# Interleaving the rows of the stacked K and Q operands in a cross-attention and mixture-of-experts kernel

## The chip, the cores and the metric

One core of one Trainium2 chip runs the whole program in one launch. The metric is the device time of one execution in microseconds (us). TensorE is the matrix engine (its two clock levels are 1.2 and 2.4 GHz), VectorE, ScalarE and GpSimd do the elementwise work (DVE, ACT and POOL in the rows), and SyncE (SP) only issues DMAs.

## The reference

The input is x, 4 batches of 512 tokens of 256 numbers, and a context of the same shape. Layer 1 is a cross-attention of 16 heads of 16 numbers. What matters, cut from the reference:

```python
kp = k @ Wk.T + bk                      # k: the context
qp = q @ Wq.T + bq                      # q: layernorm(x)
att = softmax(einsum('bhqd,bhkd->bhqk', qh, kh) / sqrt(16))
y = einsum('bhqk,bhkd->bhqd', att, vh)  # v: the context, unprojected
x = x + (y @ Wc.T + bc)
x = x + ffn(layernorm(x))               # 32 experts, top 4, and a shared expert
```

The output is x, 4 x 512 x 256 in float32.

## The kernel before

**The attention part** takes the first 342 us or so. Its work is cut into 256 units: batch b, a group of four heads, a tile of 128 queries or keys, one head. A hand-written order, `stage_plan`, puts extra stages between the units at numbered slots: the K and Q projections of a batch (each in two halves, c = 0 and 1), transposes, normalisations, routing.

**Three-part operands.** K and Q are projected in float32. Each half is written out by ScalarE (L832, L833), split into three bfloat16 parts by VectorE or GpSimd (L409 to L411) and stored to the HBM tensor `parts` by a DMA of SyncE (`store_parts`, L477). Two buffers, `full` and `part`, hold two projections; ScalarE may write the next but one only when the store of the one in its buffer has landed. From `parts` the operands of the score matmul come back into SBUF: for each head an operand has 96 rows, six blocks of sixteen (the sixteen numbers of the head), and the block i holds part `Q_PART[i]` of Q, or `K_PART[i]` of K. One matmul over the 96 rows then sums the six products of parts that make up a float32 product.

```python
Q_PART = (0, 0, 1, 0, 2, 1)
K_PART = (0, 1, 0, 2, 0, 1)
BLOCKS = len(Q_PART)
SHIFT_ROW = BLOCKS * HD      # 96
```

The operand tensors `qs` and `ks` have two buffers each, so that batch b + 1 is filled while batch b is used. Rows 96 to 98 of `qs` take three parts of minus the row maximum (`mrow`, written by `shift_rows`, L506), and the same rows of `ks` hold ones.

**How the blocks are written.** One DMA writes one block of sixteen partitions. For batch 0, `stack_half` (L486) issues six DMAs of 128 KB for each of the four halves: 16 rows, 8 heads, 512 tokens, in pieces of 1 KB. For batches 1 to 3, `stack_block` (L499) issues twelve DMAs of 256 KB, six of K and six of Q, with 16 heads. SyncE issues all these DMAs, the stores of parts, the `mrow` rows, the loads of the context and those of the shared expert's weights (`sg`, `su`, `sd`) in one written order; an entry that waits holds back all behind it.

**What TensorE does in a unit:** `m_bank` (L678) is the score tile with queries as partitions, 27 units ahead, of which VectorE takes the row maxima (L1253); the maxima of a group are split, transposed by TensorE (L612, "MR"), copied to `mrow` (L1153) and sent by DMA to rows 96 to 98; `s_bank` (L666) is the score tile with keys as partitions and the maxima subtracted, over 99 rows; ScalarE takes its exponential (L864); `o_bank` (L692) multiplies that with the values. TensorE waits for the stacked operands of batch 0's first and second half (`opnd_first`), those of each later batch (`opnd`), and for each group's `mrow` rows (`shift`). Its instruction stream is in order, so a wait at one of these holds back everything behind it.

**The rest:** from about 342 us the expert weights are loaded into the memory that the operands used, the shared expert runs, the tokens are scattered to expert rows, and 96 tiles of 128 rows go through their experts; the last stage sums each token's four rows. It begins when the last `o_bank` matmul is done.

Of the kernel before, what the change touches and what calls it, by code (L numbers as in the profile page):

```python
# [37 lines left out]
H, HD = 16, 16  # L38
C = D // P
# [11 lines left out]
BLOCKS = len(Q_PART)  # L51
SHIFT_ROW = BLOCKS * HD
# [132 lines left out]
def build(nc, x, ctxn, ctxT, wkT, wqT, wcT, bk, bq, bc, rwT, rb, sgT, suT, sdT, wall, out):  # L185
# [4 lines left out]
    with ExitStack() as ctx:  # L190
# [206 lines left out]
        def projection_no(b, name, c):  # L397

            return 4 * b + ((name == "Q") + 2 * c if b == 0 else 2 * (name == "Q") + c)
# [41 lines left out]
        def _(sp):  # L441
# [38 lines left out]
            def stack_half(b, name, c):  # L480

                n = projection_no(b, name, c)
                sp.wait_ge(parts_out[n % 2], 16 * (n // 2 + 1))
                dst, which = (qs[b % 2], Q_PART) if name == "Q" else (ks[b % 2], K_PART)
                for i, s in enumerate(which):
                    sp.dma_start(dst[i * HD:(i + 1) * HD, c * H // C:(c + 1) * H // C, :],  # L486
                                 parts_d[b, int(name == "Q"), s, c * P:(c + 1) * P].rearrange("(h d) t -> d h t", d=HD))\
                        .then_inc(opnd_first[c], 16)

            def stack_block(b, name, i):  # L490

                if i == 0:
                    n = projection_no(b, name, 1)
                    sp.wait_ge(parts_out[1 - n % 2], 8 * (n + 1))
                    sp.wait_ge(parts_out[n % 2], 16 * (n // 2 + 1))
                    if b >= 2:
                        sp.wait_ge(s_full, UNITS * BG * (b - 1))
                dst, which = (qs[b % 2], Q_PART) if name == "Q" else (ks[b % 2], K_PART)
                sp.dma_start(dst[i * HD:(i + 1) * HD, :, :],  # L499
                             parts_d[b, int(name == "Q"), which[i]].rearrange("(h d) t -> d h t", d=HD))\  # L500
                    .then_inc(opnd[b % 2], 16)

# [5 lines left out]
            for s in slots():  # L508
                for name, *arg in STAGES_AT.get(s, ()):
                    if name in ("K", "Q"):  # L510
                        b, c = arg
                        store_parts(b, name, c)
                        if (name, c) == ("K", 1) and b + 1 < B:
                            load_ctx(b + 1)
                        if b == 0:
                            stack_half(b, name, c)
                            if (name, c) == ("K", 1):
                                load_values(1)
                    if name == "MR":
                        shift_rows(*arg)  # L520
# [24 lines left out]
                if 1 <= b + 1 < B and (b or u):  # L545
                    block, odd = divmod(u - STACK_FROM, STACK_GAP)
                    if 0 <= block < 2 * BLOCKS and not odd:
                        stack_block(b + 1, "KQ"[block // BLOCKS], block % BLOCKS)
# [880 lines left out]
```

## Time and profile before

| what | us |
|---|---|
| median of 3 runs | 628.46 |
| lowest, highest | 624.8, 630.4 |
| the profiled execution's own time | 630.41 |
| span of the profiled execution | 628.6 |

The profile is of one execution, whose own time lies 1.8 us above its span (what lies around the first and last instruction) and 2.0 us above the median of the runs. Busy time and waits are read per engine; a wait is put down to the instruction or DMA that released it. Times in the rows count from the start of the span. PEclk is the mean granted clock of TensorE as a share of 2.4 GHz, so 0.50 is the lower level. DMA share is the mean busy share of the 16 DMA engines; where transfers overlap it can pass 1.

### The profile page before, as it was taken

The page shows a single profiled execution, that of the slowest core. Times are in us where ns is not written, and L with a number is a line of the kernel's source. Part 1 is how long each engine was busy: PE and PEld are TensorE (multiplying, and loading weights), DVE is VectorE, ACT ScalarE, POOL GpSimd, SP SyncE. Part 2 cuts the span into 40 slices and gives each one's busy share as a digit, 9 for nine tenths or more (in the row PEclk, how much of TensorE's full clock was granted, in tenths as well). Part 3 has the DMA queues.
Part 4 walks back from the last instruction along what each step waited for, and adds up shares of the span by engine and source line. Part 5 has one row for each costly group of instructions (what it writes and reads, how often), then busy time and mean ns, then how long its engine had stood idle before and what let it go on. Part 6 is the DMA issues. An engine that isn't in the chain of part 4 may idle for free. (4 is left out here: it accounts for less than half of the span.)

```text
span 628.6 us, 11216 instructions
## 1 busy us (share of the span) xinstructions
PE 527.1 (84%) x2875; PEld 298.5 (47%) x2876; DVE 389.8 (62%) x1239; ACT 311.3 (50%) x641; POOL 288.4 (46%) x385
## 2 busy tenths in 40 slices
PE   2656969998898797979989898989989998999990
PEld 1222223333343242422423564568878887888650
DVE  2446877768669875797655247245555555555486
ACT  1311746675565563645576130146766777667200
POOL 4615350162612644204161067616666666666462
PEclk8768998999999997998999999989999999999996
DMA  9797593039800498101002995935544555444592
GB/s 216 167 195 152 133 119 36 28 113 141 91 2 28 111 224 131 55 2 62 28 29 78 439 379 178 302 106 150 154 154 146 153 156 154 150 154 132 210 413 92
DMA packets 59511, 90.55 MB, mean 144 GB/s; under 512 B 7479, under 2 KB 50263, under 8 KB 58967
## 3 DMA queue, kind: packets, MB, share of 16 engines
q1 hardware_dynamic: 49494, 66.69, 43.7%
q0 software_dynamic: 7680, 21.37, 9.8%
q10 hardware_dynamic: 2304, 2.10, 1.0%
q8 instruction: 15, 0.25, 0.2%
q14 instruction: 18, 0.14, 0.1%
HBM read 55.56 MB, written 34.28 MB: 143 GB/s over the span
## 5 line engine op out<-in xcount | busy, mean ns | idle before, releaser
L1253 DVE TENSOR_REDUCE mx<-m_bank 128x1 f32<-128x512 f32 x256 | 167.4, 684 | 72.7 <-PE m_bank L678 70.9
L864 ACT ACTIVATE weights<-s_bank 128x512 f32<-128x512 f32 x256 | 141.9, 604 | 103.4 <-PE s_bank L666 102.8
L678 PE MATMUL m_bank<-weights 96*128 96x512 bf16 x256 | 100.9, 402 | 16.8 <-DMA weights<-parts 9.9
L1072 POOL DMA_INDIRECT choice_rows<-late,dest_k x96 | 94.1, 981 | 35.3 <-POOL dest_k L1064 24.6
L666 PE MATMUL s_bank<-weights 99*128 99x512 bf16 x256 | 98.9, 394 | 9.7 <-DMA weights<-mrow 8.6
L784 PE MATMUL m_bank<-late,early 128*128 128x128 f32 x768 | 103.0, 278 | 0.0
L784 PEld LDWEIGHTS m_bank<-late,early 128*128 128x128 f32 x768 | 94.8, 194 | 0.3 <-ACT early L895 0.2
L1033 POOL DMA_INDIRECT slot_rows<-xrow,slot_i x64 | 62.4, 975 | 51.2 <-DVEq L1241 31.6
L692 PE MATMUL o_bank<-weights 128*32 128x512 f32 x512 | 72.5, 640 | 0.0
L1370 DVE TENSOR_TENSOR late<-m_bank,late 128x128 f32<-128x128 f32 x96 | 28.0, 292 | 57.5 <-ACT late L906 57.5
L666 PEld LDWEIGHTS s_bank<-weights 99*128 99x128 bf16 x256 | 25.4, 100 | 72.3 <-ACT weights L864 30.9
L895 ACT COPY early<-weights 128x512 f32 x96 | 58.5, 609 | 1.8 <-DVE early L1341 1.3
L409 POOL TENSOR_TENSOR early<-early 128x512 f32<-128x512 f32 x12 | 14.4, 1197 | 86.5 <-ACT early L833 86.5
L776 PE MATMUL s_bank<-ident,late 128*128 128x128 f32 x192 | 38.2, 281 | 17.7 <-issue 14.8
L678 PEld LDWEIGHTS m_bank<-weights 96*128 96x128 bf16 x256 | 25.7, 101 | 53.1 <-DVE mx L1253 21.9
L882 ACT ACTIVATE early<-s_bank 128x512 f32<-128x512 f32 x16 | 9.6, 597 | 73.8 <-PE m_bank L727 73.8
L1008 POOL TENSOR_SCALAR rstd<-mv 128x4 f32<-128x4 f32 x8 | 1.9, 233 | 95.6 <-DVE mv L1141 95.6
L1359 DVE COPY late<-s_bank 128x256 f32<-128x256 f32 x96 | 40.2, 419 | 8.3 <-PE s_bank L776 8.3
L601 PE MATMUL misc<-early,late 128*128 128x512 f32 x64 | 36.3, 696 | 10.5 <-DMA early<-in_ctxT 6.1
L776 PEld LDWEIGHTS s_bank<-ident,late 128*128 128x128 f32 x192 | 25.2, 142 | 34.9 <-issue 24.0
L906 ACT ACTIVATE late<-m_bank 128x128 f32<-128x128 f32 x96 | 26.6, 278 | 23.6 <-PE m_bank L784 23.1
L1341 DVE TENSOR_TENSOR early<-m_bank,early 128x512 f32<-128x512 f32 x16 | 11.0, 689 | 43.4 <-ACT early L882 37.3
(159 smaller groups left out, 767.8 us busy)
## 6 DMA issues: line engine op xcount, KB each, us to landing
late<-slot_rows SPq DMA_DIRECT2D x96, 134.0 KB, 2.1
weights<-in_wall SPq DMA_DIRECT2D x4, 3072.0 KB, 21.4
weights<-parts SPq DMA_DIRECT2D x36, 256.0 KB, 10.8
weights<-choice_rows SPq DMA_DIRECT2D x16, 512.0 KB, 10.2
parts<-early SPq DMA_DIRECT2D x16, 384.0 KB, 2.9
slot_rows<-zeros SPq DMA_DIRECT2D x33, 134.0 KB, 3.3
weights<-parts SPq DMA_DIRECT2D x24, 128.0 KB, 4.6
early<-in_ctxT SPq DMA_DIRECT2D x4, 512.0 KB, 5.6
```

Source lines behind the costliest of these rows:

```text
L601: mm = pe.matmul(misc[:, :], w[:, i, c * P:(c + 1) * P], act[:, i, :], start=i == 0, stop=i == C - 1)
L666: pe.matmul(s_bank[s % S_BANKS][:, :], ks[b % 2][0:ROWS, h, t * P:(t + 1) * P], qs[b % 2][0:ROWS, h, :], start=True, stop=True).then_inc(s ...
L678: pe.matmul(m_bank[n % M_BANKS][:, :], qs[b % 2][0:SHIFT_ROW, h, t * P:(t + 1) * P], ks[b % 2][0:SHIFT_ROW, h, :], start=True, stop=True). ...
L692: mm = pe.matmul(o_bank[0][32 * j:32 * (j + 1), :], vaug[b % 2][:, t, h + j, :], expo[(first + j) % P_RING], start=t == 0, stop=t == QT - 1)
L776: mm = pe.transpose(s_bank[r % 2][:, i * P:(i + 1) * P], xg[:, r, i * P:(i + 1) * P], ident[:, :])
L784: mm = pe.matmul(m_bank[q][:, a * P:(a + 1) * P], gate_up[q][:, 2 * i + a, :], xT[q][:, i, :], start=i == 0, stop=i == C - 1)
L864: act.activation(expo[s % P_RING], s_bank[s % S_BANKS][:, :], ACT.Exp, scale=SCALE).then_inc(exp_done, 1)
L895: act.copy(gate_up[r % 2], weights[:, bass.ds(w, 2 * C * EH)].rearrange("p (c n) -> p c n", c=2 * C))\
L1033: pool.indirect_dma_start(slot_rows, bass.IndirectOffsetOnAxis(ap=slot_i[:, n:n + 1], axis=0), xrow[:, t, :], None).then_inc(scattered, 16)
L1072: pool.indirect_dma_start(choice_rows, bass.IndirectOffsetOnAxis(ap=dest_k[r][:, 0:1], axis=0), yo[:, r, :], None).then_inc(z_out[r], 16)
L1253: dve.tensor_reduce(mx[:, g % 2, t * GH + j:t * GH + j + 1], m_bank[n % M_BANKS][:, :], AX.X, ALU.max, negate=True).then_inc(m_done, 1)
L1359: dve.tensor_copy(xT[r % 2], s_bank[r % 2][:, 0:D].rearrange("p (c t) -> p c t", c=C)).then_inc(x_rdy, 1)
```

## The change

Two DMA destinations change. In `stack_half` and `stack_block` the sixteen rows of block i go to partitions i, i + 6, i + 12 and so on up to i + 90 instead of 16 i to 16 i + 15. K and Q are changed alike, so a matmul over the 96 rows sums the same products in another order. The sources, the sizes, the 1 KB pieces, the semaphores, the rows 96 to 98 and the order of instructions on every engine stay as they are; nothing is added, removed or moved.

```diff
@@ stack_half
-    sp.dma_start(dst[i * HD:(i + 1) * HD, c * H // C:(c + 1) * H // C, :],
+    sp.dma_start(dst[i:SHIFT_ROW:BLOCKS, c * H // C:(c + 1) * H // C, :],
                  parts_d[b, int(name == "Q"), s, c * P:(c + 1) * P].rearrange("(h d) t -> d h t", d=HD))\
         .then_inc(opnd_first[c], 16)
@@ stack_block
-    sp.dma_start(dst[i * HD:(i + 1) * HD, :, :],
+    sp.dma_start(dst[i:SHIFT_ROW:BLOCKS, :, :],
                  parts_d[b, int(name == "Q"), which[i]].rearrange("(h d) t -> d h t", d=HD))\
         .then_inc(opnd[b % 2], 16)
```

## Rows read from the trace of the kernel before

**Rows 1.** Busy time of TensorE over the span, from the page

```profile
PE 527.1 (84%) x2875; PEld 298.5 (47%) x2876; DVE 389.8 (62%) x1239; ACT 311.3 (50%) x641; POOL 288.4 (46%) x385
```

**Rows 2.** Waits of TensorE, 0 to 345 us: in total, times, longest

```profile
PE m_bank L678 <- DMA weights<-parts: 9.9, 3, 7.9
PE s_bank L666 <- DMA weights<-mrow: 8.6, 3, 4.6
...
PE misc L612 <- ACT early L833: 3.4, 1, 3.4
```

**Rows 3.** Windows: span, length, PE, PEld, DVE, ACT, POOL busy, PEclk, DMA share, GB/s

```profile
14.50:15.00 0.50, 0.00 (x0) 0.00 (x0) 0.50 (x3) 0.00 (x0) 0.00 (x0) 0.50 1.10 348
24.00:26.00 2.00, 1.98 (x4) 0.67 (x4) 1.93 (x3) 0.00 (x0) 1.89 (x3) 1.00 1.15 132
80.00:82.00 2.00, 2.00 (x16) 0.79 (x15) 1.97 (x7) 1.29 (x3) 0.00 (x0) 1.00 1.15 120
```

**Rows 4.** SyncE's queue in order of time: start, length, engine, line, what

```profile
6.92 4.31 SPq L453 DMA_DIRECT2D xres<-in_x  x3
...
26.11 0.38 SPq L477 DMA_DIRECT2D parts<-early  x1
29.53 2.67 SPq L486 DMA_DIRECT2D weights<-parts  x6
...
48.13 2.69 SPq L486 DMA_DIRECT2D weights<-parts  x6
50.86 2.16 SPq L477 DMA_DIRECT2D parts<-early  x2
```

**Rows 5.** All engines in order of time, 37 to 62 us, bracket: idle before

```profile
37.26 0.61 PE L678 MATMUL m_bank<-weights 96*128 96x512 bf16 x1 [7.94 <-DMA weights<-parts]
...
54.67 0.18 DVE L1116 TENSOR_TENSOR msplit<-mres,msplit 128x16 bf16<-128x16 f32 x1
...
57.05 0.69 ACT L832 ACTIVATE early<-misc,bq_s 128x512 f32<-128x512 f32 x1 [7.57 <-DMA parts<-early]
...
58.37 0.59 PE L612 MATMUL misc<-identb,msplit 128*12 128x128 bf16 x4 [3.37 <-ACT early L833]
```

**Rows 6.** DMA issues by line: count, KB each, us to landing

```profile
parts<-early SPq DMA_DIRECT2D x16, 384.0 KB, 2.9
```

**Rows 7.** SyncE's queue later in the attention part and at its end

```profile
74.75 4.79 SPq L499 DMA_DIRECT2D weights<-parts  x7
87.16 0.73 SPq L506 DMA_DIRECT2D weights<-mrow  x1
...
235.24 0.72 SPq L506 DMA_DIRECT2D weights<-mrow  x1
...
342.38 1.89 SPq L543 DMA_DIRECT2D weights<-in_wall  x4
```

**Rows 8.** TensorE in order of time where it waited for DMAs

```profile
94.25 0.60 PE L666 MATMUL s_bank<-weights 99*128 99x512 bf16 x1 [3.27 <-DMA weights<-mrow]
...
100.94 0.39 PE L678 MATMUL m_bank<-weights 96*128 96x512 bf16 x1 [0.48 <-DMA weights<-parts]
...
171.33 0.39 PE L678 MATMUL m_bank<-weights 96*128 96x512 bf16 x1 [1.43 <-DMA weights<-parts]
...
245.37 0.61 PE L666 MATMUL s_bank<-weights 99*128 99x512 bf16 x1 [4.58 <-DMA weights<-mrow]
```

**Rows 9.** Windows of the stall at 92 us and behind two stalls

```profile
92.00:94.00 2.00, 0.00 (x0) 0.00 (x0) 0.00 (x0) 0.00 (x0) 0.00 (x0) 1.00 1.16 120
94.25:98.00 3.75, 3.75 (x14) 1.76 (x18) 1.51 (x3) 2.00 (x4) 0.00 (x0) 0.54 1.14 115
245.37:251.40 6.03, 6.03 (x18) 1.53 (x19) 2.49 (x4) 2.90 (x5) 4.90 (x6) 0.51 0.47 63
```

**Rows 10.** VectorE in order of time around the stall at 241 us

```profile
242.55 0.66 DVE L1253 TENSOR_REDUCE mx<-m_bank 128x1 f32<-128x512 f32 x1
246.45 0.69 DVE L1253 TENSOR_REDUCE mx<-m_bank 128x1 f32<-128x512 f32 x1 [3.24 <-PE m_bank L678]
```

## The prediction

> **What bounds the kernel now.** I read the busy shares first, then the waits of TensorE over the attention part, then the rate of the DMAs in stretches, then SyncE's queue and the engines around each wait, in order of time. TensorE is busy 527.1 us, 84% of the span [rows 1]; what it loses is lost to the kernel unless another engine is late as well. Of its waits in the first 345 us three groups touch the change [rows 2]: 9.9 us for the stacked operands themselves, 8.6 us for the `mrow` rows, which are not changed but stand in the same queue behind the stacked blocks, and 3.4 us at the transposes of the first maxima, L612, which hangs on a DMA through ScalarE.
>
> The change can only act through how fast the stacking DMAs run. The rows that bear on it are three windows [rows 3]. From 14.5 to 15 us the loads of x for batches 1 to 3 run (issued from 6.92 us on [rows 4]; 1 KB pieces, spread over 128 partitions): 348 GB/s at a DMA share of 1.10. While stacked blocks run (1 KB pieces too, onto sixteen neighbouring partitions each) it is 132 GB/s from 24 to 26 us and 120 GB/s from 80 to 82 us, at a share of 1.15. So all sixteen engines are occupied either way, but a piece keeps an engine nearly three times as long: 16 x 1.10 x 1.024 / 348 = 52 ns of engine time in the one, 16 x 1.15 x 1.024 / 120 = 157 ns in the other. The piece size is the same and both read from HBM. What differs is where the pieces land. After the change the sixteen rows are spread over 91 partitions.
>
> The Trainium skill says why that could matter: SBUF — State Buffer, section "Door 1: The DMA port swizzle", gives 128 partitions 16 ports by bits of the partition number; sixteen neighbours reach four, which it puts at about 109 GB/s. By its formula the stepped rows of a block reach 13 or 14 ports, with at most two rows on one, which makes an estimate of about 218 GB/s. The trace agrees with the first half of that (120 GB/s in the window at 80 us, where the blocks are whole); no run here yet shows the second.
>
> **The new rate.** From the rows the bounds are 132 GB/s (nothing gained) and 348 GB/s (as a load over all partitions). Below the rate of before lies the rival on the other side, priced further down. The nearest row in kind is the 348, same pieces and same direction, but over 128 partitions rather than sixteen, so I take the middle, 240 GB/s. SyncE issues six half blocks, 786 KB, in 2.69 us [rows 4], which is 292 GB/s, so more than that would bring the start nothing.
>
> **The change part by part: the start.** The four halves of batch 0 sit on a chain.
>
> - The first `m_bank` matmul starts at 37.26 us after 7.94 us of waiting for `weights<-parts` [rows 5]; the six DMAs were issued from 29.53 us [rows 4]. 786 KB at 132 GB/s takes 5.95 us, at 240 GB/s 3.28 us: 2.7 us saved. Their issue waited for the store of Q's first half, issued at 26.11 us; it took 3.4 us because K's blocks were still in the rings, against a median of 2.9 us [rows 6]: 0.5 us saved. Together 3.2 us; all engines but the DMAs idle or work ahead there.
> - The second: ScalarE at 57.05 us waited 7.57 us for `parts<-early` [rows 5], a store issued at 50.86 us right behind the six blocks issued from 48.13 us [rows 4]. TensorE's transposes L612 waited 3.37 us for that ScalarE output. With blocks that end some 2.7 us earlier, on a chain that has gained already through a shorter queue, the store lands before it is asked for. Next late is VectorE's last split of the maxima, which ended at 54.85 us [rows 5], before TensorE went idle at 55.0 (58.37 less 3.37). So 3.4 us saved.
>
> Start: 6.6 us.
>
> **The steady part.** Batches 1 to 3 each bring in twelve blocks of 262 KB, 3.1 MB: 26 us at 120 GB/s, 13 us at 240. Everything issued behind them waits in the same rings. The `mrow` rows issued at 87.16 us, behind seven blocks from 74.75 us and some before [rows 7], released TensorE only at 94.25 us, after 3.27 us of idling [rows 8]; those issued at 235.24 us released it at 245.37 us, after 4.58 us; the third wait of that sort makes up the 8.6 us with these two [rows 2], 0.7 us, and the last blocks themselves cost 0.48 us (100.94) and 1.43 us (171.33) [rows 8]. With the transfer halved the backlog is gone by 87 us (seven blocks, 1.8 MB, need 7.6 us from 74.75) and by 235 us, and an `mrow` transfer without backlog should land before it is wanted, 3.8 us after its issue at 87.16 (90.98 is 94.25 less 3.27); a store of 384 KB, thirty times as much, has a median of 2.9 us [rows 6]. Sum: 3.27 + 4.58 + 0.7 + 0.48 + 1.43 = 10.5 us.
>
> Is that idling covered by anything? From 92 to 94 us every engine shows 0.00 busy [rows 9]: there it is all loss. At 241 us it is not: TensorE stops at 240.79 (245.37 less 4.58), but VectorE works until 243.21 (242.55 plus 0.66) and idles 3.24 us after that [rows 10]. Its work up to there would be late next, so I give back 2.4 us. Left: 8.1 us.
>
> **The clock.** After both long stalls the granted clock fell: 0.54 on the mean over 94.25 to 98.00 us and 0.51 over 245.37 to 251.40 [rows 9], the lower level of 1.2 GHz for nearly all of it, with TensorE busy throughout. If it does not idle before, that work runs at 2.4 GHz: 0.46 x 3.75 = 1.7 us and 0.49 x 6.03 = 3.0 us, together 4.7 us. VectorE bounds this from below at 0.69 us a unit [rows 10], which is about what is left there, so I take the 4.7 whole, as the softest of the terms; 0 is its lower end.
>
> **Sum.** 6.6 + 8.1 + 4.7 = 19.4 us against the profiled execution's 630.4 us: 611.0 us. All of it lies ahead of 342 us, where SyncE, having waited for the last `o_bank` matmul, issues the expert weights [rows 7]; what comes after starts when the last `o_bank` matmul is done and is not touched, so it moves forward whole. The profiled execution lies 2 us above the median of the runs, 628.46; with the soft clock term I keep 611.0 as the forecast and leave those 2 us to the range. The ends: with the clock term and the second start term at 0, 8.1 + 3.2 gives 619.1 us; with the lower clock at the start gone as well (an `m_bank` matmul takes 0.61 us at 37 us and 0.39 us later [rows 5, 8]; some 3 us, an estimate) and the 2.4 us not given back, about 605 us, 603 from the median. For a measurement of this kernel about 1%, 6.3 us, can be told from no change.
>
> **The rivals.**
>
> *The rate is not set by the destination.* The source of a block is read in 1 KB pieces whose heads lie 16 KB apart in HBM, by sixteen engines at once, and that stays. For it: 132 and 120 GB/s are seen only with this source. Against: nothing in the windows points at reading; the x loads also jump, 128 KB from tile to tile, and run at 348 GB/s. Then every wait stays, and it is 630 us, 628 by the median.
>
> *The DMAs get faster, but the stalls are replaced.* The attention part has other waits close behind, VectorE's maxima above all; if the clock returns nothing, and the second start wait passes to the maxima, 8.1 + 3.2 = 11.3 us are left: 619 us. If VectorE also eats the short ones, 622. For it: VectorE worked on for 2.4 us in one of the stalls. Against: in the other every engine stood still.
>
> *Slower: a DMA with a partition step is cut over fewer engines.* Place: every stacked block. If eight engines moved it, each at the 52 ns a piece of the fast window, the rate would still be 8 x 1.024 / 0.052 = 158 GB/s, not slower. It decides from six engines down (118 GB/s). With four, 79 GB/s, six half blocks take 10 us instead of 6 and twelve blocks 40 us instead of 26: 4 us at each of two places at the start, and about 14 us at each of the three batches' ends, where 0.5 to 1.4 us of waiting for the last blocks show that there is no slack: 630 + 50 = 680 us. Against: both patterns have sixteen rows outermost, and the share of 1.15 shows sixteen engines at work on sixteen rows now.
>
> The Trainium skill bears on that last one: DMA: Bandwidth & Descriptors, section "Why a DMA increments its semaphore by 16 and not by 1", has the number of engines follow from the size of the slowest dimension alone, sixteen in both kernels. By that rule this rival is out; the share of 1.15 agrees for the kernel before, and I lower its chance for it.
>
> **How the numbers follow.** Forecast (605 to 616 us): 0.63. Faster rate but stalls partly replaced (616 to 622): 0.25. Same rate, no change: 0.09. Fewer engines, slower: 0.03. So faster by over 1%: 0.88; within 1%: 0.09; slower: 0.03. The range from 603 to 622 us takes in the first two and leaves out the others, 12 in 100, and what lies beyond its ends.
>
> **What would show it.** Right: windows with stacked blocks at 200 GB/s or more; the last blocks landing in a few us instead of 10; no `mrow` wait of TensorE above 1 us; the first `m_bank` matmul near 34 us; L612 without a ScalarE wait; the first `s_bank` matmul some 7 us earlier; the attention part ending near 323 us and the stretch behind it as long as before. Wrong: a rate still near 120 GB/s; or a rate of 240 with the attention part's end hardly moved, VectorE named as the releaser of new waits.

## The result and the profile after

| | before | after |
|---|---|---|
| median of the runs, us | 626.63 (4 runs, 624.3 to 630.4) | 609.12 (4 runs, 608.3 to 611.4) |
| profiled execution: own time / span, us | 630.41 / 628.6 | 608.29 / 606.4 |
| first `s_bank` matmul, us from the span's start | 64.39 | 59.84 |
| load of the expert weights issued, us | 342.38 | 320.46 |

The ratio is 0.972, 95% interval 0.966 to 0.978: faster, by 17.5 us between the medians. The two profiled executions lie 22.1 us apart, as the one of before is the slowest of its runs and the one of after the fastest. Of these 22.1 us, 21.9 are gone when the expert weights are issued (342.38 less 320.46). Behind that point the span is as long as it was: 285.9 us (606.4 less 320.46), and 286.2 before.

Where the 21.9 us came from: 4.55 us ahead of the first `s_bank` matmul, 17.4 us between it and the expert weights. First the rate. Windows of the changed kernel while blocks run, and one around the place of the old stall [rows 3, 9]:

```profile
74.00:76.00 2.00, 2.00 (x14) 0.50 (x12) 2.00 (x5) 1.98 (x5) 0.00 (x0) 1.00 1.12 217
76.00:78.00 2.00, 1.86 (x13) 0.80 (x9) 1.90 (x10) 0.95 (x2) 0.87 (x2) 1.00 1.13 205
...
92.00:94.00 2.00, 1.60 (x9) 0.61 (x7) 1.64 (x7) 1.46 (x3) 0.00 (x0) 1.00 0.00 0
```

217 and 205 GB/s instead of 120, at nearly the same DMA share (1.12 and 1.13, 1.15 before). At 92 us nothing is in flight any more, and TensorE works. Landing times by line fell from 10.8 to 4.9 us for a 256 KB block and from 4.6 to 2.5 us for a half block:

```profile
weights<-parts SPq DMA_DIRECT2D x36, 256.0 KB, 4.9
...
weights<-parts SPq DMA_DIRECT2D x24, 128.0 KB, 2.5
```

TensorE's waits, 0 to 345 us [rows 2]:

```profile
PE m_bank L678 <- DVE mx L1253: 9.1, 17, 1.4
...
PE m_bank L678 <- DMA weights<-parts: 3.2, 1, 3.2
...
PE misc L612 <- ACT early L833: 1.5, 1, 1.5
...
PE s_bank L666 <- DMA weights<-mrow: 0.8, 1, 0.8
```

Of the waits for `mrow` only a new one at the first `s_bank` matmul is left, 0.8 us; those of the steady part are gone. What is left for the stacked operands is the first one, 3.2 us; VectorE's maxima took some of the freed time (L1253, 9.1 us in all, 6.6 before).

SyncE's queue [rows 4, 7] and the start [rows 5]:

```profile
27.97 3.77 SPq L486 DMA_DIRECT2D weights<-parts  x6
...
45.65 3.78 SPq L486 DMA_DIRECT2D weights<-parts  x6
49.48 1.12 SPq L477 DMA_DIRECT2D parts<-early  x2
...
69.70 4.54 SPq L499 DMA_DIRECT2D weights<-parts  x7
81.85 0.77 SPq L506 DMA_DIRECT2D weights<-mrow  x1
...
320.46 1.87 SPq L543 DMA_DIRECT2D weights<-in_wall  x4
```

```profile
33.67 0.39 PE L678 MATMUL m_bank<-weights 96*128 96x512 bf16 x1 [3.23 <-DMA weights<-parts]
...
52.49 0.69 ACT L832 ACTIVATE early<-misc,bq_s 128x512 f32<-128x512 f32 x1 [5.49 <-DMA parts<-early]
...
53.81 0.39 PE L612 MATMUL misc<-identb,msplit 128*12 128x128 bf16 x4 [1.49 <-ACT early L833]
...
59.84 0.38 PE L666 MATMUL s_bank<-weights 99*128 99x512 bf16 x1 [0.81 <-DMA weights<-mrow]
```

The reader should see three things: the first `m_bank` matmul at 33.67 instead of 37.26 us; six half blocks that now take SyncE 3.77 us to issue instead of 2.67; and ScalarE's wait at 52.49 us, still 5.49 us, with 1.49 us passed on to L612.

The steady part as a whole, before and after, the same 1325 matmuls in both (columns as in [rows 3]):

```profile
64.39:342.38 277.99, 244.60 (x1325) 90.80 (x1326) 205.37 (x473) 163.71 (x308) 98.80 (x110) 0.96 0.43 76
```

```profile
59.84:320.46 260.62, 235.69 (x1325) 89.67 (x1326) 203.84 (x472) 161.83 (x306) 98.62 (x110) 0.99 0.29 81
```

TensorE is busy 8.9 us less for the same instructions (244.60 to 235.69) and idle 8.5 us less (33.39 to 24.93). The first is the clock: its mean went from 0.96 to 0.99. At least a third of this is not owed to the change, as the part on the prediction shows.

### The profile page after: what moved, and what is told of

Its sections match the earlier page's. It is cut to its first block and busy times, and to the rows that moved or that the text cites. A ratio compares the mean times of both kernels' runs of the same rounds, so it can differ in the third digit from the quotient of the medians.

```text
span 606.4 us, 11216 instructions
## 1 busy us (share of the span) xinstructions
PE 520.1 (86%) x2875; PEld 297.0 (49%) x2876; DVE 391.4 (65%) x1239; ACT 310.1 (51%) x641; POOL 288.1 (48%) x385
## 5 line engine op out<-in xcount | busy, mean ns | idle before, releaser
L1253 DVE TENSOR_REDUCE mx<-m_bank 128x1 f32<-128x512 f32 x256 | 166.6, 684 | 50.1 <-PE m_bank L678 48.4
L678 PE MATMUL m_bank<-weights 96*128 96x512 bf16 x256 | 97.4, 388 | 12.8 <-DVE mx L1253 9.1
L666 PE MATMUL s_bank<-weights 99*128 99x512 bf16 x256 | 96.5, 385 | 1.8 <-ACT weights L864 1.0
L692 PE MATMUL o_bank<-weights 128*32 128x512 f32 x512 | 69.9, 619 | 0.0
L601 PE MATMUL misc<-early,late 128*128 128x512 f32 x64 | 39.4, 748 | 10.8 <-DMA early<-in_ctxT 6.4
```

The source lines that it names most:

```text
L601: mm = pe.matmul(misc[:, :], w[:, i, c * P:(c + 1) * P], act[:, i, :], start=i == 0, stop=i == C - 1)
L666: pe.matmul(s_bank[s % S_BANKS][:, :], ks[b % 2][0:ROWS, h, t * P:(t + 1) * P], qs[b % 2][0:ROWS, h, :], start=True, stop=True).then_inc(s ...
L678: pe.matmul(m_bank[n % M_BANKS][:, :], qs[b % 2][0:SHIFT_ROW, h, t * P:(t + 1) * P], ks[b % 2][0:SHIFT_ROW, h, :], start=True, stop=True). ...
L692: mm = pe.matmul(o_bank[0][32 * j:32 * (j + 1), :], vaug[b % 2][:, t, h + j, :], expo[(first + j) % P_RING], start=t == 0, stop=t == QT - 1)
L1253: dve.tensor_reduce(mx[:, g % 2, t * GH + j:t * GH + j + 1], m_bank[n % M_BANKS][:, :], AX.X, ALU.max, negate=True).then_inc(m_done, 1)
```

## The experiments

Ratios are to the kernel before, run on the same chip.

| run | what | median us | ratio, 95% interval |
|---|---|---|---|
| e1 | eleven series of DMAs by themselves | (longer by the series) | - |
| e2 | batch 0 interleaved only | 623.27 | 0.996, 0.992 to 0.999 |
| e3 | batches 1 to 3 interleaved only | 613.56 | 0.980, 0.976 to 0.985 |
| e4 | old rows, issue of blocks paced | 626.63 | 1.001, 0.997 to 1.005 |
| e5 | old rows, `mrow` issued by ScalarE | 643.38 | 1.031, 1.024 to 1.038 |
| e6 | step 2 | 609.30 | 0.974, 0.968 to 0.981 |
| e7 | step 3 | 610.92 | 0.975, 0.968 to 0.982 |
| e8 | as changed, half blocks on two queues | 608.96 | 0.974, 0.969 to 0.980 |
| e9 | old rows, blocks from unit 1 | 640.96 | 1.021, 1.014 to 1.028 |
| e10 | as changed, blocks from unit 1 | 614.41 | 0.982, 0.975 to 0.989 |

**e1: the rate by itself.** Ahead of the first load stand eleven series of DMAs, each waited for. Size, pieces and the 16 KB between an engine's source rows are those of a block, and the source is x in HBM; only the destination rows differ, and in two series the order of the source rows.

```diff
+    series(12, range(0, 96, 16), 1)               # sixteen neighbours, as before
+    series(12, (0, 1, 32, 33, 64, 65), 2)
+    series(12, range(3), 3)
+    series(12, range(4), 4)
+    series(12, range(6), 6)                       # as changed
+    series(12, range(8), 8)
+    series(12, range(0, 96, 16), 1, heads_apart=False)
+    series(12, range(6), 6, heads_apart=False)
+    full(12)                                      # 128 partitions
+    series(5, (0,), 1)
+    series(10, (0, 64), 1)
```

> The changed kernel, with eleven series of DMAs put ahead of its first load, each series waited for before the next is issued: 256 KB per DMA, 1 KB pieces read from x, written to sixteen partitions with a step of 1 (bases 0, 16, ... 80 in turn), 2, 3, 4, 6 and 8; then step 1 and step 6 with the source rows of an engine side by side instead of 16 KB apart; then 256 KB onto 128 partitions; then step 1 always at partition 0; then step 1 at partitions 0 and 64 in turn. Theory (the rate is set by how many of the sixteen rows share a part of SBUF's write side): step 1 runs at about 120 GB/s and step 6 at 205 to 217 GB/s as in the two profiles; steps 2, 4 and 8, which by the port formula of the Trainium skill (SBUF - State Buffer, Door 1) put two rows on each of eight ports, run at some 200 GB/s or more, and step 3 at first partitions 0 to 2, three rows on some of eight ports, lies below them, at 140 to 190 GB/s, although its rows span more partitions than those of step 2. Rival A (the distance of the rows sets it): the rate rises with the step, 1 < 2 < 3 < 4 < 6 < 8. Rival B (the source sets it): step 1 with the source rows side by side runs as fast as step 6, and step 6 gains as well. By the theory the step 1 series at partition 0 alone is at 110 to 120 GB/s, and at 0 and 64 in turn no slower.

One window from the middle of each series, in the order of the diff (columns as in [rows 3]; the last two numbers are the DMA share and GB/s):

```profile
10.00:12.00 2.00, 0.00 (x0) 0.00 (x0) 0.00 (x0) 0.00 (x0) 0.00 (x0) 1.00 1.14 119
...
36.00:38.00 2.00, 0.00 (x0) 0.00 (x0) 0.00 (x0) 0.00 (x0) 0.00 (x0) 1.00 1.14 219
...
60.00:62.00 2.00, 0.00 (x0) 0.00 (x0) 0.00 (x0) 0.00 (x0) 0.00 (x0) 1.00 1.15 130
...
80.00:82.00 2.00, 0.00 (x0) 0.00 (x0) 0.00 (x0) 0.00 (x0) 0.00 (x0) 1.00 1.13 193
...
100.00:102.00 2.00, 0.00 (x0) 0.00 (x0) 0.00 (x0) 0.00 (x0) 0.00 (x0) 1.00 1.13 204
...
114.00:116.00 2.00, 0.00 (x0) 0.00 (x0) 0.00 (x0) 0.00 (x0) 0.00 (x0) 1.00 1.14 203
...
140.00:142.00 2.00, 0.00 (x0) 0.00 (x0) 0.00 (x0) 0.00 (x0) 0.00 (x0) 1.00 1.13 131
...
160.00:162.00 2.00, 0.00 (x0) 0.00 (x0) 0.00 (x0) 0.00 (x0) 0.00 (x0) 1.00 0.98 246
...
176.00:178.00 2.00, 0.00 (x0) 0.00 (x0) 0.00 (x0) 0.00 (x0) 0.00 (x0) 1.00 0.92 317
...
188.00:190.00 2.00, 0.00 (x0) 0.00 (x0) 0.00 (x0) 0.00 (x0) 0.00 (x0) 1.00 1.16 98
...
206.00:208.00 2.00, 0.00 (x0) 0.00 (x0) 0.00 (x0) 0.00 (x0) 0.00 (x0) 1.00 1.14 111
```

Step 1: 119. Step 2: 219. Step 3: 130. Step 4: 193. Step 6: 204. Step 8: 203. Step 1 and step 6 with the source rows side by side: 131 and 246. 128 partitions: 317. Partition 0 alone: 98; 0 and 64 in turn: 111. Within a series the full windows differ: step 2 goes from 205 to 221 GB/s, step 6 from 204 to 223, step 8 from 192 to 205. The DMA share is 0.92 or more in all the windows shown.

Rival A falls: step 3, over 46 partitions, is slower than step 2 over 31, and steps 4 and 8 are no faster than step 2. Rival B falls as the main cause: the same source at step 1 and step 6 gives 119 and 204, and a kinder source lifts step 1 only to 131. What orders the series is the largest number of the sixteen rows that share one of SBUF's ports by the formula of the Trainium skill (SBUF — State Buffer, section "Door 1: The DMA port swizzle"): four at step 1, three at step 3 from partitions 0 to 2, two at steps 2, 4, 6 and 8. The number of ports reached does not order them: by the same formula it is eight at steps 2 and 3, and thirteen or fourteen at step 6. The trace agrees with the largest number in more than the order: 98 GB/s with four rows on each port would make 98 x 4 / 3 = 131 with three and 98 x 4 / 2 = 196 with two, against 130 and 193 measured at steps 3 and 4; steps 2 and 6 lie above that. Two expectations missed. Step 3 came out below 140 to 190 GB/s, as if a DMA waited for the ports that carry three rows and gained nothing from those that carry one. Partition 0 alone came out below 110 to 120. The Trainium skill's 27 GB/s for a port (same section) would be 109 for four. Measured are 98 where the base never changes, and 111 to 119 where successive DMAs go to other ports; that they overlap there is the likely reason, not shown.

**e2 and e3: the two edits apart.** e2 keeps the old destination in `stack_block`, e3 in `stack_half`.

```diff
 e2:
-    sp.dma_start(dst[i:SHIFT_ROW:BLOCKS, :, :],
+    sp.dma_start(dst[i * HD:(i + 1) * HD, :, :],
 e3:
-    sp.dma_start(dst[i:SHIFT_ROW:BLOCKS, c * H // C:(c + 1) * H // C, :],
+    sp.dma_start(dst[i * HD:(i + 1) * HD, c * H // C:(c + 1) * H // C, :],
```

> Only batch 0's twenty-four half-block DMAs are interleaved; the blocks of batches 1 to 3 lie as before. Theory (the two edits add up: the start gains what the two profiles show between the first s_bank matmuls, 64.39 against 59.84 us, 4.6 us): 622 us beside 626.6 of before, ratio 0.993; the stalls of TensorE at mrow of 3.3 and 4.6 us are still there, 4 to 5 us earlier. Rival (a gain at the start is given back in the stalls that follow, since the blocks queue from a fixed point): 626 us, ratio 1.00.

> Only the blocks of batches 1 to 3 are interleaved, batch 0 as before. Theory: the part from the first s_bank matmul to the load of the expert weights is as short as in the changed kernel (260.6 us instead of 278.0), so 609 us, ratio 0.972; with the start as before 613.5 us, ratio 0.979. No wait of TensorE for mrow above 1 us. Rival (the start is what counts): 620 us or more.

Against a median of 626.52 us for before, e2 gains 3.3 us and e3 13.0 us, together 16.2 of the 17.5. So the edits add up, and the blocks of the later batches are four fifths of it. e2 is 1.3 us above its forecast of 622; e3 came out at the second of its two figures, 613.5, the one with the start as before. In e2 the stalls at `mrow` are there, earlier; the waits of 0.5 and 1.4 us for the last blocks are not:

```profile
90.43 0.61 PE L666 MATMUL s_bank<-weights 99*128 99x512 bf16 x1 [3.79 <-DMA weights<-mrow]
...
162.03 0.61 PE L666 MATMUL s_bank<-weights 99*128 99x512 bf16 x1 [2.02 <-DMA weights<-mrow]
...
241.45 0.61 PE L666 MATMUL s_bank<-weights 99*128 99x512 bf16 x1 [4.09 <-DMA weights<-mrow]
```

In e3 two of TensorE's largest waits are (0 to 345 us)

```profile
PE m_bank L678 <- DVE mx L1253: 9.5, 19, 1.5
PE m_bank L678 <- DMA weights<-parts: 6.8, 1, 6.8
```

with the old wait for batch 0's half blocks and none for `mrow` beyond the first group's, 1.06 us at 63.67.

**e6 and e7: other ways of interleaving.** 

```diff
-    dst[i:SHIFT_ROW:BLOCKS, ...]
+    dst[first:first + step * (HD - 1) + 1:step, ...]   # first = i // step * step * HD + i % step, step 2 or 3
```

> As the changed kernel, but blocks are interleaved in pairs: step 2, block i from partition 32 * (i // 2) + i % 2. By the series of the rate run (205 to 221 GB/s for step 2, 204 to 223 for step 6) blocks run as fast as in the changed kernel, so 609 to 612 us, ratio 0.972 to 0.977. Rival (it matters that all six blocks lie over the same 91 partitions): 615 us or more.

> Blocks interleaved in threes: step 3, block i from partition 48 * (i // 3) + i % 3. The first three blocks of each operand run at 130 to 140 GB/s by the rate run, the other three at up to 210. Twelve blocks then take 18 to 20 us instead of 26 or 15. Theory (a backlog costs only as far as it reaches past the mrow issue and past the blocks' own due time): the 3.3 us stall goes, since seven blocks from 74.75 us would end near 86 us, and most of the others, so nearer to the changed kernel than to before: 611 to 616 us. Rival (time falls evenly with the transfer time): 618 us.

Step 2 equals step 6, as its rate does. Step 3, half of whose blocks should run at 130 GB/s by e1, came out at 610.9 us, just under the 611 to 616 expected and within the interval of both. The median time to land of a 256 KB block is 5.7 us there, 5.2 at step 2 and 4.9 at step 6. So the time does not follow the rate evenly: once the backlog is gone before somebody waits, more rate brings nothing that can be measured here.

**e4, e5, e9: the queue, with the old rows.** These ask whether the steady part was lost to the place of `mrow` behind the blocks rather than to the rate. In all three the forecast missed.

```diff
 e4:
+    sp.wait_ge(s_full, s)
     stack_block(b + 1, "KQ"[block // BLOCKS], block % BLOCKS)
 e5: shift_rows moved from SyncE to ScalarE
-    sp.wait_ge(misc_free, through("MR", g))
-    sp.dma_start(qs[b % 2][SHIFT_ROW:ROWS, gg * GH:(gg + 1) * GH, :], mrow[:, :]).then_inc(shift[g % 2], 16)
+    act.wait_ge(misc_free, through("MR", g))
+    act.dma_start(qs[b % 2][SHIFT_ROW:ROWS, gg * GH:(gg + 1) * GH, :], mrow[:, :]).then_inc(shift[g % 2], 16)
 e9 and e10:
-    STACK_FROM, STACK_GAP = 8, 2
+    STACK_FROM, STACK_GAP = 1, 2
```

> The kernel before with one wait more: SyncE issues a block of batches 1 to 3 only when as many units are done as its slot in the written order, so that no long row of blocks stands in the rings ahead of mrow. The rows lie as before and the rate of a block stays at 110 to 120 GB/s. Theory (the steady part lost its time to mrow standing behind a backlog, not to the rate itself): the stalls of 3.3 and 4.6 us at mrow go, and with them most of the lower clock; 8 to 13 us are gained, 614 to 618 us. Rival (only faster transfers help; twelve blocks at 2.2 us just fill the 24 units that they are issued in, so the last ones come too late): new waits for weights<-parts of several us per batch, 627 us or slower.

> The kernel before with the sixteen mrow DMAs issued by ScalarE instead of SyncE, so that they stand in another queue's rings; all rows lie as before. Theory (mrow came late because it stood behind the blocks in the same rings): TensorE's waits for mrow of 3.3 and 4.6 us go or fall below 1 us, the blocks still run at 110 to 120 GB/s and TensorE still waits for weights<-parts or waits longer for them; of the 17 us of the steady part 5 to 10 are gained, 617 to 622 us. ScalarE pays 0.7 us for each of the sixteen issues, which is not on the path for most of them. Rival (whatever is in flight beside slow blocks is slow, in any queue): the mrow waits stay above 2 us, 626 us. The pacing of the blocks has shown that spreading their issue over the units does not do it, as a block takes longer than the two units it was given.

> The kernel before with one number changed: the blocks of the next batch stand in SyncE's order from unit 1 of a batch on instead of unit 8 (STACK_FROM = 1), so four blocks stand ahead of a batch's second mrow, eight between that and the third, and none behind the third; before it was one, eight and three. The rows lie as before, so a block still runs at 110 to 120 GB/s. Theory (the steady part was lost to what stands ahead of mrow and of the blocks' due time in one order of issue, and the rate only sets how long that is): the waits for weights<-parts in the steady part go, the mrow waits shrink to 0 to 2 us, and 8 to 14 us are gained, 612 to 619 us, without a row moved. Rival (the rate itself is needed, the queue only shifts the stall): mrow waits of 3 us and more, 624 us or slower.

e4 changed nothing that can be measured. TensorE's waits for `mrow` in its profile:

```profile
95.50 0.61 PE L667 MATMUL s_bank<-weights 99*128 99x512 bf16 x1 [3.66 <-DMA weights<-mrow]
...
243.28 0.39 PE L667 MATMUL s_bank<-weights 99*128 99x512 bf16 x1 [2.01 <-DMA weights<-mrow]
```

Two units last less than the 2.2 us of a block where they run freely (seven blocks were let go within 7.85 us), so the backlog grew all the same. The pace was too fast to be a test; what it shows is only that spreading the issue over these units is not enough at 120 GB/s.

e5 is slower. ScalarE issued the second group's `mrow` at 73.12 us, and TensorE got it at 85.25, after 8.49 us:

```profile
71.09 11.87 SPq L499 DMA_DIRECT2D weights<-parts  x10
...
73.12 0.74 ACTq L843 DMA_DIRECT2D weights<-mrow  x1
...
85.25 0.61 PE L659 MATMUL s_bank<-weights 99*128 99x512 bf16 x1 [8.49 <-DMA weights<-mrow]
```

Another queue does not get it past the blocks: it lands 12 us after its issue, as if it stood behind all that had been issued before. The same happens again at 227.54 us, where it lands at 240.13. The run has a second effect mixed in: SyncE no longer waits for `mrow` between blocks, so twelve blocks go out in a row, and some six of them stand ahead of this `mrow` where one did before. Six blocks and the 512 KB load of the context ahead of them make 2.1 MB; from 69.4 us, the first block, to 85.2 us, when it had landed, the DMA engines moved 2.7 MB (15.8 us at 171 GB/s). That a small transfer in another queue does not pass them is shown; that the longer backlog makes the stall longer than any of before fits e9, where the queue is unchanged, and is not separated from the change of queue here.

e9 has the same rows, the same rate and the same queue as before, and only more blocks ahead of the second `mrow`. Its waits grew:

```profile
82.45 0.61 PE L666 MATMUL s_bank<-weights 99*128 99x512 bf16 x1 [6.51 <-DMA weights<-mrow]
...
155.07 0.61 PE L666 MATMUL s_bank<-weights 99*128 99x512 bf16 x1 [4.93 <-DMA weights<-mrow]
...
258.30 0.61 PE L666 MATMUL s_bank<-weights 99*128 99x512 bf16 x1 [5.68 <-DMA weights<-mrow]
```

6.51 and 4.93 us at the second `mrow` of batches 0 and 1, which cost nothing before, 1.52 us at that of batch 2, and 5.68 us at the third of batch 2, which cost 4.58; the third of batches 0 and 1, now with no blocks right ahead, no longer cost anything. So the order of issue alone moves the time, by 2% here, and in the direction of what stands ahead of `mrow`. The forecast overlooked how soon the second `mrow` follows on the four blocks (72.52 us, blocks from 68.25), with a 512 KB load of the context among them.

**e10** is the changed kernel with that order.

> The changed kernel with the blocks in SyncE's order from unit 1 on as well. Theory: there is no wait for mrow or blocks left in its steady part, so nothing is gained: 608 to 611 us, ratio 0.972. Rival (backlogs still cost something that the waits of TensorE do not show): 606 us or faster.

It came out at 614.4 us, above the expected 608 to 611: `mrow` is waited for again, 1.70 us at the second `mrow` of batch 1 behind four blocks at the new rate,

```profile
135.74 0.39 PE L666 MATMUL s_bank<-weights 99*128 99x512 bf16 x1 [1.70 <-DMA weights<-mrow]
```

where e9 waited 4.93. The first `mrow` was waited for too, 2.73 us, but it is issued ahead of the blocks, so the order does not explain that. The intervals of e10 and the changed kernel overlap, so that it is slower is likely, not settled.

**e8: two queues for the start.** 

```diff
 stack_half on SyncE:
     for i, s in enumerate(which):
+        if i % 2:
+            continue
 and on ScalarE, after its stages:
+    act.wait_ge(parts_out[n % 2], 16 * (n // 2 + 1))
+    for i, s in enumerate(which):
+        if i % 2 == 0:
+            continue
+        act.dma_start(dst[i:SHIFT_ROW:BLOCKS, ...], parts_d[b, ...]).then_inc(opnd_first[c], 16)
```

> The changed kernel, with blocks 1, 3 and 5 of each half of batch 0 issued by ScalarE, blocks 0, 2 and 4 by SyncE as before. In the changed kernel six stepped half blocks take SyncE 3.77 us to issue (2.69 before the change) and the DMA share meanwhile is only 0.56 to 0.70. Theory (the start is now bound by the issue): six are issued in about 1.9 us, the first m_bank matmul comes at 31.5 to 32.5 us instead of 33.67, the wait of 1.5 us at L612 goes, 606 to 607 us beside 609. Rival (the landing is bound elsewhere, or ScalarE's own work is held up by the issue): 609 us or slower.

609 us, no better than the changed kernel. The issue did become short, and the operands came no sooner:

```profile
28.76 1.84 SPq L488 DMA_DIRECT2D weights<-parts  x3
28.76 2.12 ACTq L857 DMA_DIRECT2D weights<-parts  x3
...
34.24 0.39 PE L680 MATMUL m_bank<-weights 96*128 96x512 bf16 x1 [2.18 <-DMA weights<-parts]
```

Six half blocks were issued in 2.1 us instead of 3.77, but from the first issue to the matmul it is 5.48 us (34.24 less 28.76) against 5.70 in the changed kernel (33.67 less 27.97). So the issue by SyncE was not what bounded that landing. The wait at L612 fell to 0.6 us, with L612 at 53.39, 0.4 us earlier; the first `mrow` was then waited for 2.0 us, and the first `s_bank` matmul came at 59.41, also 0.4 us earlier. The shorter wait alone is no sign of the issue: in e2, which issues as the changed kernel does, it is 0.6 us as well, with L612 at 53.79, as TensorE came to it later, at a mean clock of 0.76 from the first `m_bank` matmul on against 0.83 in the changed kernel. No version tried beats the changed kernel.

## Why the prediction was right, and where its terms were off

- **The rate.** Forecast 240 GB/s, between 132 and 348; measured 205 to 217 in the kernel and 204 to 223 by itself. The cause, where the rows land, held (e1); the choice of the middle was a little high, and the estimate of 218 that stands beside it in the prediction was nearer. That sixteen engines stay at work held as well: the share is 1.12 with stepped rows. The Trainium skill's rule agrees (DMA: Bandwidth & Descriptors, section "Why a DMA increments its semaphore by 16 and not by 1"): the slowest dimension of source and destination sets the number, here sixteen.
- **The start, 6.6 us, was too large: 4.55 us.** The first step came out in sum, 3.2 us forecast and 3.59 measured, but not in its parts. From the issue to the first matmul it is 2.0 us less (7.73 to 5.70; 2.7 forecast). The store ahead of the issue takes 0.9 us less (3.42 to 2.52; 0.5 forecast). The other 0.7 us were there ahead of the first changed DMA, at the store of K's first half (issued at 17.12 us before and 16.45 after), and are luck. The second step, "So 3.4 us saved" at L612, is the one that failed: 1.9 us (3.37 to 1.49). The prediction let the store "land before it is asked for". It landed 4.56 us earlier (ScalarE at 52.49 instead of 57.05), but TensorE reached L612 2.7 us earlier too (52.3 instead of 55.0), so a wait was left; L612 moved by 4.56 us and the first `s_bank` matmul by 4.55. A part of the lateness is the issue: with stepped rows SyncE needs 3.78 us for six half blocks, where the prediction took 2.69 as unchanged, and the store stands behind them until 49.48 us. e8 shows that this is the smaller part: there the store goes out at 47.53 us and lands only 0.4 us earlier (ScalarE at 52.07). What holds it beyond that was not separated from the blocks ahead of it.
- **The idling of the steady part, 8.1 us, held in sum: 8.5 us** (33.39 to 24.93). The waits named there are gone, and the waits for VectorE's maxima grew. The 2.4 us given back at the stall of 241 us were 1.2 there, and 0.9 where the waits of 0.70 and 1.43 us stood (TensorE idles 3.4 and 1.2 us less in these two stretches, the second and third below). That the blocks' transfers made the waits for `mrow` is shown by e3 (blocks alone: waits gone) and e2 (halves alone: waits kept); that it is what stands ahead of `mrow` in time, by e9, where order alone makes them longer.
- **The clock, 4.7 us, held where the prediction placed it: 4.6 us.** The windows below run from one wait at L612 to the next, the same stretches in each trace (columns as in [rows 3]; PEclk is third from the end). The first two hold the long stalls, the third begins behind a wait of 1.37 us, the fourth behind one of 1.00. Before:

```profile
85.67:105.20 19.53, 15.24 (x81) 5.44 (x81) 11.93 (x24) 10.21 (x19) 5.35 (x4) 0.91 0.79 81
233.75:255.92 22.17, 17.05 (x81) 5.93 (x81) 14.08 (x33) 9.42 (x17) 10.96 (x11) 0.85 0.79 148
155.89:175.58 19.69, 16.96 (x88) 6.49 (x88) 14.06 (x33) 10.37 (x19) 11.44 (x10) 0.92 0.79 81
271.90:291.61 19.71, 14.83 (x78) 4.20 (x78) 17.61 (x52) 9.18 (x17) 2.56 (x3) 0.91 0.04 15
```

  After:

```profile
80.37:94.13 13.76, 13.23 (x80) 4.96 (x81) 11.64 (x24) 10.05 (x19) 5.34 (x4) 1.00 0.26 59
219.18:235.35 16.17, 14.43 (x80) 5.46 (x80) 13.85 (x33) 9.07 (x17) 6.18 (x7) 1.00 0.32 73
144.51:161.12 16.61, 15.13 (x89) 6.49 (x89) 13.81 (x33) 10.16 (x19) 11.43 (x10) 1.00 0.20 49
251.33:269.69 18.36, 13.41 (x77) 4.06 (x77) 17.58 (x52) 9.07 (x17) 2.55 (x3) 1.00 0.05 17
```

  The third and fourth in e8, which has stepped rows too:

```profile
144.22:162.36 18.14, 16.66 (x89) 6.62 (x89) 13.91 (x33) 10.15 (x19) 11.45 (x10) 0.91 0.18 45
251.08:271.50 20.42, 16.14 (x78) 4.68 (x78) 17.73 (x52) 9.52 (x17) 2.56 (x3) 0.83 0.04 15
```

  In the first two stretches TensorE is busy 2.0 and 2.6 us less. The other 4.3 of the 8.9 us lie elsewhere, 1.8 and 1.4 of them in the third and fourth stretch, and there the rows do not decide: e8 runs both partly at the lower level with stepped rows, while with the old rows e9 runs the third (15.14 us busy) and e4 the fourth (13.41) at 1.00. Why the clock falls behind a wait in one execution and not behind the same wait in another stays open; it makes the whole of this term hard to forecast.
- **The rest of the kernel** moved forward whole, as forecast.
- **The rivals.** "The rate is not set by the destination": e1. "Fewer engines": the share and the rate. "The stalls are replaced": only in part, as above. Of the signs that the prediction named, two did not come: L612 still waits for ScalarE, and the first `s_bank` matmul is 4.55 us earlier instead of some 7.

The gain forecast was 19.4 us. By the medians it is 17.5, close to the forecast less the 2.0 us too much at the start. That 611.0 us came so near to 609.1 is partly luck: the sum was taken from an execution 3.8 us above the median of before, and this error points the other way than the one at the start. The 22.1 us between the two profiles hold the other stretches at the lower level as well.

## What to carry to other kernels

The rate of these 16-row loads depends on which partitions the engines write at the same time, so for a tile of few rows look at the DMA share beside the GB/s: engines fully busy at a third of the rate of a 128-partition load are a sign that the rows collide. A step between the rows costs little, but it has to be the right one: steps of 2, 4, 6 and 8 brought 190 GB/s and more here, a step of 3 from partitions 0 to 2 only 130 to 140. A slow bulk transfer is paid for by the small one that is issued behind it; look for the wait at the small one. When the backlog clears before somebody waits for it, stop: more rate brought nothing that could be measured here (e6 and e7). Before a difference in TensorE's busy time is put down to a change, look at the same stretch in other runs: at least a third of it was not the change here.

## What was not expected of the hardware

- A DMA to stepped partitions takes longer to issue: 3.77 us for six half blocks against 2.67 to neighbours, and 0.58 us for a lone block (68.43) against 0.42 (73.73 before). A row of seven blocks does not show it: 4.54 and 4.79 us.
- A DMA of 12 KB issued from another engine's queue landed 12 us later, beside blocks that were issued ahead of it and behind it in SyncE's queue (e5).
- With the source rows of an engine side by side instead of 16 KB apart, step 6 rises from 204 to 246 GB/s in the windows shown (e1), step 1 only from 119 to 131: once the destination is spread, the source shows.
- The half blocks of e8, issued in 2.1 us, took nearly as long to land as those issued in 3.77 us (5.48 and 5.70 us to the matmul); what bounds them then was not found.
